# Moving the context copies to VectorE and regrouping ScalarE's side work in a fused attention and feed-forward layer

## What was changed

The table of places, `USES`, has one entry for each side product: its step, its kind, its index. A `proj` or `v` product is done in two parts, the first four steps ahead of the entry.

- Context copies go from ScalarE (behind the exponential of steps 18, 34, 50 and 2) to VectorE (behind the row maximum of the same steps).
- ScalarE's rounding of inputs and contexts moves to steps 19, 27, 59 and step 11 of the next round, each behind a fourth exponential, in steps where ScalarE has no other side operation; the contexts' low parts on GpSimd are split in halves accordingly.
- Some side products change places, so that `nm` 0 is at step 47, and `wo` 1 at step 35.
- The row maxima of the next sequence start at step 14 instead of step 20; the splits of the first feed-forward weights and the first products in the last round are earlier.
- SyncE's list of transfers within a round is reordered.

```diff
-MAX_FROM = 20
-USES = ((7, "v", 0), (15, "v", 1), (19, "wo", 0), (23, "nm", 1), (27, "wo", 1),
-        (35, "proj", 0), (43, "proj", 1), (51, "proj", 2), (55, "nm", 0), (63, "proj", 3),
+MAX_FROM = 14
+USES = ((7, "v", 0), (15, "v", 1), (19, "wo", 0), (23, "nm", 1), (31, "proj", 0),
+        (35, "wo", 1), (43, "proj", 1), (47, "nm", 0), (55, "proj", 2), (63, "proj", 3),
...
-HIGH_AT = {15: 0, 23: 1}
-LOW_AT = {17: 0, 25: 1}
+HIGH_AT = {19: 0, 27: 1}
+LOW_AT = {22: 0, 29: 1}
...
+KEEP_AT = 2
...
-CTX_HIGH_AT = {54: 0, 58: 1}
+CTX_HIGH_AT = (59, 11)
...
-PRODUCTS_AT = {31 + 8 * i + 4 * c: (i, c) for i in range(4) for c in range(CH)}
+PRODUCTS_AT = {u: (i // CH, i % CH) for i, u in enumerate((27, 31, 39, 43, 47, 51, 55, 59))}
...
-SPLIT_WEIGHTS_AT = {18: 0, 24: 1, 37: 2, 41: 3}
+SPLIT_WEIGHTS_AT = {13: 0, 16: 1, 37: 2, 41: 3}
...
@@ sync: slot @@
                     maxima(s, e, 1)
+                if more:
+                    load(s + 1, 1 - e, 1, which=(1,))
                 if has_a(s):
                     sync.wait_ge(xt_low, s * 2 + 6)
...
                 if has_w(s):
+                    widen(s - 1)
+                if has_a(s):
+                    save(s + 2, 0, 0)
+                if has_e(s):
+                    move(s, 1)
+                if s == BATCH - 2:
+                    load_feed_forward()
+                if has_w(s):
                     if has_o(s):
                         sync.wait_ge(side_read, used(s, "wo", 1))
                     sync.dma_start(x_res[:], x_view[s - 1]).then_inc(xres_in, 16)
-                    widen(s - 1)
-                if more:
-                    load(s + 1, 1 - e, 1, which=(1,))
-                if s == BATCH - 2:
-                    load_feed_forward()
-                if has_e(s):
-                    move(s, 1)
                 if has_a(s):
-                    save(s + 2, 0, 0)
                     save(s + 2, 0, 1)
...
@@ tensor: fill_part @@
-                    if part == 0:
-                        pe.wait_ge(xt_low, s * 2 + 6)
+                    pe.wait_ge(xt_low, s * 2 + 5 + part)
...
@@ scalar @@
-            def keep_context(b, s, g):
-                act.wait_ge(pv_done, b * 16 + 4 * g + 4)
-                wait(act, ctx_moved[g % KEPT], (b * GROUPS + g) // KEPT * MOVES)
-                nc.scalar.activation(ctx_t[:, g % KEPT, :], ps_pv[:], ACT.Copy).then_inc(ctx_kept, 1)
...
                     if has_e(s):
                         exponential(s, e, u)
-                        if u % 16 == 2 and u > 16:
-                            keep_context(s, s, u // 16 - 1)
-                    if u == 2 and has_w(s):
-                        keep_context(s - 1, s, GROUPS - 1)
...
-                    if u in CTX_HIGH_AT and has_w(s):
-                        context_high(CTX_HIGH_AT[u], s - 1)
+                    if u == CTX_HIGH_AT[1] and has_w(s - 1):
+                        context_high(1, s - 2)
+                    if u == CTX_HIGH_AT[0] and has_w(s):
+                        context_high(0, s - 1)
...
@@ vector @@
+            def keep_context(b, g):
+                dve.wait_ge(pv_done, b * 16 + 4 * g + 4)
+                wait(dve, ctx_moved[g % KEPT], (b * GROUPS + g) // KEPT * MOVES)
+                nc.vector.tensor_copy(ctx_t[:, g % KEPT, :], ps_pv[:]).then_inc(ctx_kept, 1)
...
                     for a, n in max_at(s, u):
                         row_max(a, n)
+                    if has_e(s) and u % 16 == KEEP_AT and u > 16:
+                        keep_context(s, u // 16 - 1)
+                    if u == KEEP_AT and has_w(s):
+                        keep_context(s - 1, GROUPS - 1)
```

More of the change, by code:

```diff
@@ L449, in move @@
                 sync.wait_ge(ctx_kept, b * GROUPS + g + 1)
-                wait(sync, ct_low, b - 1)
+                wait(sync, ct_low, 2 * (b - 1))
                 for j in range(4):
@@ L513, in slot @@
                     sync.dma_start(x_res[:], x_view[s - 1]).then_inc(xres_in, 16)
-                    widen(s - 1)
-                if more:
-                    load(s + 1, 1 - e, 1, which=(1,))
-                if s == BATCH - 2:
-                    load_feed_forward()
-                if has_e(s):
-                    move(s, 1)
                 if has_a(s):
-                    save(s + 2, 0, 0)
                     save(s + 2, 0, 1)
                     wait(sync, exp_full, s * STEPS + STEPS // 2)
-                    if s != FIRST:
+                    if s == FIRST:
+                        save(s + 2, 1, 0)
+                    else:
                         load(s + 2, e, 0, which=(0,))
+                if within(s, -1, BATCH - 2):
+                    maxima(s, 1 - e, 0)
                 if has_e(s):
@@ L530, in slot @@
                 if has_a(s):
[L531 to L534, removed]
                     load(s + 2, e, 0, which=(0, 1) if s == FIRST else (1,))
+                    if s != FIRST:
+                        save(s + 2, 1, 0)
                 if s == BATCH - 2:
@@ L693, in fill @@
                 if kind == "wo":
-                    pe.wait_ge(ct_low, s - 1)
+                    pe.wait_ge(ct_low, 2 * (s - 1))
                     for h in range(2):
@@ L868, in exponential @@
                 nc.scalar.activation(probs[:, u % 8, :], ps_exp[u % 2][:], ACT.Exp).then_inc(exp_done, 1)
-            def keep_context(b, s, g):
-                act.wait_ge(pv_done, b * 16 + 4 * g + 4)
-                wait(act, ctx_moved[g % KEPT], (b * GROUPS + g) // KEPT * MOVES)
-                nc.scalar.activation(ctx_t[:, g % KEPT, :], ps_pv[:], ACT.Copy).then_inc(ctx_kept, 1)
             def context_high(i, w):
[L876 to L880, removed]
+                act.wait_ge(ctx_scaled, w + 1)
+                if w > 0:
+                    act.wait_ge(side_full, used(w + 1, "wo", 1))
                 nc.scalar.activation(ct_hi[:, i], ctx_rows[:, w % 2, i], ACT.Copy).then_inc(ct_high, 1)
@@ L944, in slot @@
                             read(kind, i, s, e)
-                    if u in CTX_HIGH_AT and has_w(s):
-                        context_high(CTX_HIGH_AT[u], s - 1)
+                    if u == CTX_HIGH_AT[1] and has_w(s - 1):
+                        context_high(1, s - 2)
+                    if u == CTX_HIGH_AT[0] and has_w(s):
+                        context_high(0, s - 1)
+                    if s == LAST and u == STEPS - 1:
+                        context_high(1, s - 1)
                     if s == FIRST and u in SECOND_AT and SECOND_AT[u][1]:
@@ L963, in _ @@
             slots(act, slot)
-            keep_context(BATCH - 1, BATCH, GROUPS - 1)
             act.wait_ge(side_read, used(BATCH - 1, "wr", 0))
@@ L1195, in f_slot @@
                 if begin:
+                    keep_context(BATCH - 1, GROUPS - 1)
                     normalise(0, BATCH - 3)
@@ L1280, in scale, with context_low @@
                 nc.gpsimd.tensor_tensor(ctx_rows[:, w % 2], ctx_rows[:, w % 2], inv_wide[:], ALU.mult).then_inc(ctx_scaled, 1)
-            def context_low(w):
-                pool.wait_ge(ct_high, w * 2 + 2)
-                nc.gpsimd.tensor_tensor(ct_lo[:], ctx_rows[:, w % 2], ct_hi[:].bitcast(F32), ALU.subtract).then_inc(ct_low, 1)
+            def context_low(i, w):
+                pool.wait_ge(ct_high, w * 2 + i + 1)
+                nc.gpsimd.tensor_tensor(ct_lo[:, i], ctx_rows[:, w % 2, i], ct_hi[:, i].bitcast(F32), ALU.subtract).then_inc(ct_low, 1)
             def slot(s, e):
+                if has_w(s - 1):
+                    context_low(1, s - 2)
                 if has_w(s):
@@ L1289, in slot @@
                     add_bias(s - 1)
-                    context_low(s - 1)
                 if has_o(s):
                     deviations(s - 2)
+                if has_w(s):
+                    context_low(0, s - 1)
+                if s == LAST:
+                    context_low(1, s - 1)
             slots(pool, slot)
@@ L1304, in f_slot @@
                         if isinstance(s, int) and s == 0 and i == 0:
-                            context_low(BATCH - 1)
+                            context_low(0, BATCH - 1)
+                            context_low(1, BATCH - 1)
                 if isinstance(s, int) and s < 1:
```

## The program it belongs to

```python
q, k, v = (split_heads(x @ W + b) for W, b in ((Wq, bq), (Wk, bk), (Wv, bv)))
scores = einsum('bhqd,bhkd->bhqk', q, k) * scale + bias          # bias = slope[h] * (k - q)
ctx    = einsum('bhqk,bhkd->bhqd', softmax(scores), v)
x      = layernorm(x + ctx @ Wo + bo)
probs  = softmax(x @ Wr.T)
y      = (gelu(x @ W1[7] + b1[7]) @ W2[7] + b2[7]) * probs[:, 7:8]
out    = layernorm(x + y)
```

## Baseline

| | us |
|---|---|
| median of 3 runs | 1362.31 (1361.13 to 1363.66) |
| profiled execution, its own time | 1359.38 |
| span of its profile | 1357.6 |
| busy in the span: TensorE, VectorE, ScalarE, GpSimd | 1311.9, 1037.5, 837.4, 240.1 |
| busy in the 60 us from 420 on: TensorE, VectorE, ScalarE, GpSimd | 59.70, 51.80, 46.41, 8.34 |
| exponentials between 300 and 900 us | 697 |
| context copies by ScalarE (line 873) in that stretch, mean of one | 43, 0.594 |

### Its profile

One profiled execution on the slowest core, in us unless ns is written; L12 is line 12 of the kernel. 1 busy time (PEld: TensorE's weight loads), 2 busy tenths in 40 slices (PEclk: granted clock), 3 DMA queues, 4 the chain that ended last, 5 costly groups with the idle time before them and its releaser, 6 DMA issues.

```text
span 1357.6 us, 23142 instructions
## 1 busy us (share of the span) xinstructions
PE 1311.9 (97%) x8071; PEld 768.3 (57%) x8071; DVE 1037.5 (76%) x1539; ACT 837.4 (62%) x1491; POOL 240.1 (18%) x183
## 2 busy tenths in 40 slices
PE   4899999999999999999999999899999999999997
PEld 3434344443444444444444344344889999999997
DVE  5888888888888888888888888882865665665665
ACT  2278777777777777777777777776333333433331
POOL 0000202112011121120211202113522222222221
PEclk8699999999999999999999999999999999999999
DMA  6865768668677586676856867631231121121120
GB/s 194 149 133 106 165 120 170 127 126 171 137 153 154 129 162 137 135 157 138 160 135 122 170 127 156 135 118 47 64 109 47 46 93 46 46 93 46 47 92 31
DMA packets 119059, 159.29 MB, mean 117 GB/s; under 512 B 20488, under 2 KB 64920, under 8 KB 118936
## 3 DMA queue, kind: packets, MB, share of 16 engines
q1 hardware_dynamic: 118976, 158.22, 52.8%
HBM read 97.34 MB, written 50.99 MB: 109 GB/s over the span
## 4 chain that ended last, share of the span: by engine, by line
PE 90%; DVE 3%; ACT 3%; issue 1%; SPq 1%; DMA 1%; POOL 0%; POOLq 0%; DVEq 0%; ACTq 0%
PE ps_exp L609 20%; PE ps_pv L619 19%; PE ps_max L823 13%; PE ps_max L800 13%; PE ps_max L638 7%; PE ps_side L668 4%; PE ps_side L595 3%; PE ps_side L596 2%; PE ps_side L597 2%; PE ps_side L670 2%; PE ps_side L669 2%; ACT probs L868 1%; PE ps_pv L781 1%; DVE mx L1017 1%; PE ps_exp L766 1%
## 5 line engine op out<-in xcount | busy, mean ns | idle before, releaser
L868 ACT ACTIVATE probs<-ps_exp 128x512 f32<-128x512 f32 x1024 | 568.5, 598 | 205.0 <-PE ps_exp L609 200.3
L1017 DVE TENSOR_REDUCE mx<-ps_max 128x2 f32<-128x1024 f32 x512 | 616.6, 1217 | 84.9 <-PE ps_max L638 84.4
L609 PE MATMUL ps_exp<-qs,ks 52*128 52x512 f32 x1024 | 409.0, 462 | 13.7 <-ACT probs L868 11.7
L638 PE MATMUL ps_max<-ks,qs 50*128 50x512 f32 x1024 | 372.2, 456 | 11.1 <-DVE mx L1017 8.0
L609 PEld LDWEIGHTS ps_exp<-qs,ks 52*128 52x128 f32 x1024 | 163.5, 184 | 336.8 <-ACT probs L868 296.3
L619 PE MATMUL ps_pv<-probs,vals 128*32 128x512 f32 x2048 | 274.3, 608 | 1.2 <-ACT probs L868 1.2
L982 ACT ACTIVATE act_out<-ps_max,b 128x512 f32<-128x512 f32 x128 | 88.1, 691 | 174.4 <-PE ps_max L800 173.4
L823 PE MATMUL ps_max<-w,h_hi 128*128 128x256 f32 x1024 | 191.6, 286 | 0.1
L800 PE MATMUL ps_max<-xt_hi,w 128*128 128x512 f32 x512 | 182.2, 401 | 2.8 <-DVE xt_lo L1194 2.6
L823 PEld LDWEIGHTS ps_max<-w,h_hi 128*128 128x128 f32 x1024 | 161.1, 190 | 4.2 <-DVE ffn L1151 0.3
L638 PEld LDWEIGHTS ps_max<-ks,qs 50*128 50x128 f32 x1024 | 148.6, 189 | 20.1 <-DVE mx L1017 14.2
(11 more groups left out here) (138 smaller groups left out, 1468.2 us busy)
## 6 DMA issues: line engine op xcount, KB each, us to landing
qs<-q_parts_dram SPq DMA_DIRECT2D x186, 128.0 KB, 4.2
ks<-k_parts_dram SPq DMA_DIRECT2D x186, 128.0 KB, 5.6
q_parts_dram<-q_parts SPq DMA_DIRECT2D x64, 256.0 KB, 3.5
k_parts_dram<-k_parts SPq DMA_DIRECT2D x64, 256.0 KB, 4.8
rows_to_turn<-attn_out SPq DMA_DIRECT2D x18, 512.0 KB, 4.6
xt<-in_inputs_turned SPq DMA_DIRECT2D x16, 512.0 KB, 3.8
ctx_rows<-ctx_t SPq DMA_DIRECT2D x256, 32.0 KB
x_res<-in_L_attn_inputs SPq DMA_DIRECT2D x16, 512.0 KB, 5.5
```

The lines of the kernel that those rows point to most:

```text
L609: nc.tensor.matmul(ps_exp[u % 2][:], ks[e][low:low + ROWS_EXP, c, kt * P:(kt + 1) * P], qs[e][low:low + ROWS_EXP, c, :], start=True, stop= ...
L638: last = nc.tensor.matmul(ps_max[n % 2][:, odd, :], qs[e][low:low + ROWS_MAX, c, qt * P:(qt + 1) * P], ks[e][low:low + ROWS_MAX, c, :], st ...
L868: nc.scalar.activation(probs[:, u % 8, :], ps_exp[u % 2][:], ACT.Exp).then_inc(exp_done, 1)
L1017: nc.vector.tensor_reduce(mx[:, c // 4, qt, :].rearrange("p (o c) -> p o c", o=2)[:, :, c % 4:c % 4 + 1], ps_max[n % 2][:], AX_X, ALU.max) ...
```

## Forecast, written ahead of the run

TensorE, with pauses, was taken to bound the attention rounds. Pauses of 3.1 us would become about 2.2 us, 0.9 us in each of some 13 full rounds, 12 us: predicted 1351 us, range 1338 to 1366.

## Timing with the edit

Run time went up by 0.95%.

| | before | after |
|---|---|---|
| median, us | 1361.81 | 1374.95 (1373.72 to 1376.52) |
| ratio | | 1.0095 (1.0077 to 1.0112) |
| span of the profile, us | 1357.6 | 1372.8 |
| last block of scores for the exponential starts, us | 938.0 | 953.8 |
| TensorE, VectorE, ScalarE busy from 300 to 900 us | 591.33, 516.68, 460.65 | 562.46, 530.49, 433.37 |

The change made the kernel slower by 0.95%. The whole loss lies ahead of the feed-forward part: the last block of scores of the attention rounds starts 15.8 us later, and what follows it takes as long as before (1357.6 - 938.0 = 419.6 us, and 1372.8 - 953.8 = 419.0 us).

What follows compares the result with a forecast made beforehand.

Steps and rivals of the forecast that it cites:

- What bounds the kernel: Attention rounds: TensorE sets the pace, but with pauses of 3.1 us in a round of 55.1 us.
- a copy on ScalarE: Context copies in attention rounds: each delays a late exponential and costs about 0.36 us, four times a round 1.4 us.
- The gain of the rest: Context rounding and other crowded steps: estimated cost 1.7 us a round; spread behind fourth exponentials, most should go.
- The price of the copy: VectorE: a 128x512 operation reading PSUM takes 0.69 us; four copies add 2.8 us to 47.6 us busy a round.
- The waits for copies: Value products wait for copies behind row maxima: near 1 us at step 2, 0.5 to 0.8 at 50; 18, 34 hidden.
- The sum: Full attention rounds: pauses of 3.1 us become about 2.2 us, 0.9 us gained in each of some 13, 12 us.
- these two rounds: Rounds without projections, VectorE already fullest, lose about 2 us; the last round gains that back.
- strongest counter-case: Attention rounds: VectorE over 95% full lags, TensorE waits 4 us a round, not 3.1; about 1374 us; slower overall 0.23.

## Afterwards

### Why the prediction was wrong

The prediction was 1351 us, 0.8% faster, and the kernel came out at 1374.95 us, 0.95% slower.

**The main cause.** A copy of the contexts stands on VectorE behind the row maximum of its step, and TensorE can't start the next group's first value product before that copy is done, since both use the one buffer `ps_pv`. So at steps 2, 34 and 50 the product waits through a row maximum of 1.2 us and whatever stood ahead of that, besides the 0.68 us of the copy; at step 18 the long output product of step 19 hides all of it. With the copies alone moved in this way the kernel took 1377.0 us, against 1361.42 us. With the copy put ahead of the row maximum, and nothing else altered, the kernel took 1334.46 us instead of 1374.95 us, and TensorE's wait for copies fell from 27.6 to 0.2 us in 600 us. There the copies are cheaper than on ScalarE, where the same kernel took 1344.35 us: the new engine was not the mistake, the place in its queue was.

**What bounds the kernel: right, but one pause was put down to the wrong operation.** TensorE sets the pace and the rest are pauses; the prediction put them at 3.1 us of a round of 55.1 us. Counted over a round of 55.39 us they are 2.6 us. It priced a copy on ScalarE at 0.36 us, four times a round. That holds for three of the four (1.07 us). At step 18 the pause of the same size comes from elsewhere: it is over before the copy begins, and with the copies alone moved off ScalarE it stays at 0.36 us. The trace puts it behind ScalarE's rounding of the inputs at step 15; no run moved that rounding alone.

**The gain of the rest: right in kind, a little too large in size.** The prediction priced the other pauses at 1.7 us a round and let most of them go, some 1.1 us. They were 1.56 us and all of them went, but 0.63 us of new ones came that it had not foreseen, both in VectorE's queue: TensorE waits for the low part of the inputs at step 31 and for the last row maximum ahead of the turned maxima at step 47. The rest of the change is worth 1.5% by itself even so: with the copies left on ScalarE the kernel took 1344.35 us. Part of that gain, 0.36 us a round, is that ScalarE's copy of step 34 then hides beside the output product of step 35.

**The price of the copy: right.** 0.69 us was estimated from another operation of the same size that reads PSUM; 0.677 us was measured.

**The waits for copies: the step that failed.** The prediction saw that the value product waits for a copy behind a row maximum. It summed the stalls to nearly 1 us at step 2 and 0.5 to 0.8 us at step 50, and nothing at steps 18 and 34, 1.5 to 1.8 us a round, and let them "eat most of" the 1.4 us that it charged to ScalarE's copies (by its own figures they eat all of it). Measured:

| copy of step | expected | measured |
|---|---|---|
| 2 | about 1 | 1.24 |
| 18 | 0 | 0 |
| 34 | 0 | 0.57 |
| 50 | 0.5 to 0.8 | 1.07 |

That is 2.88 us, against 1.07 us for the same copies on ScalarE. At step 2 the reading was right and the sum too low. In the kernel before, VectorE's row maximum there began at 503.27 us and the value product at 504.33 us, after a pause of 0.36 us. A copy behind that row maximum would end at 503.27 + 1.2 + 0.7 = 505.2 us, which is 1.2 us after 503.97 us, where the product would start without any pause; 1.24 us was measured. Step 34 was taken as hidden by the long output product of step 35; TensorE does have 0.68 us more to do there, but VectorE comes to its row maximum late, behind the read of a projection (which had itself waited for ScalarE) and two statistics. At step 50 the two statistics were reckoned with and the turned maxima of step 47, which the change had just put ahead of them, were not: in the chain, VectorE's `m_parts` at 496.05 is followed without a gap by row maximum, statistics, row maximum and copy, until 500.25.

**The sum.** The copies cost 2.88 us of a round instead of 1.07, the other pauses 0.63 instead of 1.56: 1.81 - 0.93 is 0.9 us lost a round, where 0.9 us gained was predicted. The twelve full rounds, of sequences 2 to 13, lose 10.3 us in this way: the kernel after is 5.1 us late at the value product of step 5 in the round of sequence 2 and 15.4 us late at that of sequence 14. The 5.1 us are lost at the start; 2.6 us of delay are there with the copies left on ScalarE too, and this part was not taken apart (from 60 to 70 us the granted clock was 0.70 of full before and 0.50 after). The round without projections loses 2.5 us more and the last one gives 2.0 us back, which leaves the 15.8 us at the last block of scores (13.1 us between the medians). The prediction had 2 us and the same back for these two rounds. Its size was met, its ground was not shown: 2.1 of the 2.5 us fall in two groups of four steps at a lower TensorE clock, told of below, and with the copy ahead of the row maximum the same round gained 2.3 us on the kernel before.

The prediction's strongest counter-case, 1374 us, has the time almost to the microsecond and waits for copies in it; its ground, a VectorE over 95% full that lags all through a round, was not the reason. VectorE was busy 53.64 of 60 us (89%) in the slow kernel and 55.48 of 60 us (92%) in the one with the copy ahead of the row maximum.

The Trainium skill, PSUM — Partial Sum Buffer, section "Engine vs sequencer instructions", says that the queues of ScalarE, VectorE and GpSimd are strictly first in, first out. This case's traces agree: the copy's input was finished before the row maximum of its step began, and it still started only when that was over, 1.1 us later (the value product of step 49 ended at 497.1 us; in the timeline of VectorE the row maximum starts at 498.44 and the copy at 499.57). That is why one place in the program is worth 3% here.

### What to carry to other kernels

An operation that frees a buffer for the bottleneck engine goes ahead of operations in its queue whose results have slack, here the row maxima with two buffers; behind them its price is not its own 0.68 us but the whole queue ahead of it. Before moving work to a less busy engine, write down for each moved operation when its input is ready, what that engine has in its list just then, and when the waiting engine needs the result; add up late reads, normalisations and statistics as well as the operation named. Before charging a pause to an operation, see that the operation starts before the pause is over. And change the place of work in two steps: here a gain of 1.5% and a loss of more than 2% were timed as one change.

### What the runs showed of the hardware

VectorE's copy of 128x512 fp32 values from PSUM took 0.677 us; its rounding copy of the same size from SBUF (`h_hi` from `act_out`, in the feed-forward part) took 0.453 us. The Trainium skill, VectorE: DVE Perf Modes, section "Why PSUM operands drop a tier", says that an fp32 operand in PSUM is held to the basic rate, and the two durations agree in direction.

In the profile after, TensorE's granted clock fell to its lower level, 1.2 GHz, from about 893 to 903 us, in a round that has no side products besides the output products and the maxima. The busy times in stretches of 2 us (PE, PEld, DVE, ACT, POOL, then the granted clock, DMA share and GB/s):

```profile
890.00:892.00 2.00, 0.98 (x4) 0.48 (x4) 2.00 (x4) 1.74 (x4) 0.00 (x0) 1.00 1.02 338
892.00:894.00 2.00, 1.70 (x12) 0.66 (x12) 1.38 (x2) 0.00 (x0) 0.87 (x1) 0.81 0.16 42
894.00:896.00 2.00, 1.74 (x9) 0.78 (x6) 1.23 (x1) 1.41 (x3) 1.50 (x1) 0.50 0.23 49
```

Before it fell, TensorE had been busy 0.98 of 2 us, in a wait for a copy. At the lower level two groups of four steps took 4.56 and 4.25 us where the neighbours take 3.09 us. Before the change the same two groups took 3.61 and 3.09 us, so 2.1 us of the loss of 15.8 us in this profile fall here. Waits of 1 us in the full rounds did not bring the clock down. In the round of sequence 14 the profiles of the four other kernels show the clock at 1.00. Whether other executions have the same dip isn't known; it is not needed for the loss, which is there in each full round at full clock.
